# Two attention layers on eight cores: the little query tile first in each round, its high parts made in the same round, low parts in job order

## The chip, the cores and the metric

The kernel runs on the 8 NeuronCores of one Trainium2 chip, as one launch. Each core does the work of one of two batch entries: cores 0 to 3 the first, 4 to 7 the second. The metric is the device time in microseconds (us) of the slowest core. Lower is better.

## The reference

An input x of shape (2, 1024, 128) goes through two layers, with a layer norm after each half:

```python
x = layernorm(x + attention_0(x, wq, wk, wv, wo))     # 16 heads of 64, causal, S = 1024
x = layernorm(x + int8_linear(x, weight_q, weight_scale, bias))
x = layernorm(x + attention_1(x, Wqkv, Wo, ghost))    # ghost is added to the softmax's sum
x = layernorm(x + gated_ternary_ffn(x, w1, w2, h1, h2, w3))
```

The change touches the first attention alone. For every head h and query row it computes

```python
scores = (q @ k.T) * 64 ** -0.5            # masked to keys that are not later than the query
p = exp(scores - max(scores))
out[:, h] = (p @ v) / p.sum(-1)
```

## The kernel before

Each core computes the first attention for all 16 heads and 1024 rows of its batch entry. Heads come in pairs (e = 0, 1), rows in 8 tiles of 128. By causality tile m sees (m + 1) x 128 keys, so tiles are joined to jobs of equal size: a round n is a pair p = n // 4 and i = n % 4, with the BIG tile 7 - i (1024, 896, 768 or 640 keys) and the LITTLE tile i (128, 256, 384 or 512 keys), for both heads of the pair. There are 8 pairs and 32 rounds, and a round always has 1152 keys for each head.

For precision, matrices are split in a high and a low part. Scores take three matmuls (high x low, low x high, high x high), and probabilities are written as two f16 matrices, `hl_job`: the high part and what is left, the low part. The steps of a round, for each size and head, are:

- PE: `scores` (line 798) into PSUM, `big0`/`big1` (two banks each, 0 to 3) or `small0`/`small1` (banks 4 and 5).
- DVE: `negate` (L1116) scales, masks, writes the negated scores to `p_job` in SBUF and makes their row bound, `neg_max`.
- ACT: `exp1`. For BIG it writes the f16 high part (L982) and then the f32 exponential (L984); for LITTLE the f32 exponential alone.
- DVE: step `hi` makes the f16 high part of LITTLE from the f32 one (L1250).
- POOL: step `hi` subtracts, low part = f32 - high part (L602), for both sizes.
- SP: step `hi` issues one DMA transpose for each head (L513), `hl_job` to `pT_job`, 128 x 2304 f16.
- PE: `values` (L805 to L807), three rounds later (LAG = 3), 27 matmuls for each head into PSUM `av0`/`av1`.
- DVE: `normalise` (step `norm1h`, L1144, L1145) divides by the sum and writes `o_first`.

Beside this, a round carries items: work for later rounds that needs a PSUM bank. An item is some matmuls or PE transposes into a bank of a ring, then a copy by ACT to the high part (L898), then a subtraction by DVE to the low part (the remainder, L1026; L1066 for values). In rounds i = 0, 1, 2 of a pair the items are the next pair's weights (`qkw`, 256 columns), its two halves of k, and its two halves of q (512 columns each). In round i = 3 of the first four pairs they are two value items of the second eight heads; the last pair has one output-weight item in i = 1 and in i = 2. All of these use `HEAD_RING = [4, 5]`, the two banks of the LITTLE scores. The first three rounds also carry value items in banks 6 and 7 (`turn`, and `now` items at the end of the round).

The order on every engine is one hand-written list of steps, `PLAN`; each engine walks it and issues what is its own, in that order. `first_heads` writes the part for the first attention. For DVE a step ("rest", ...) marks where the remainder of an item is made; the item's place itself counts for PE and ACT. Before, a round reads: BIG scores, items, values of head 0 (of round n - 3), BIG reductions with the items' remainders between them, step `hi` of the round before, LITTLE scores, values of head 1, BIG exponentials, LITTLE reductions, LITTLE exponentials, `norm1h`.

Waits that matter here: `scores` waits, for both heads first, until the last reduction of its banks is made and until every item that used them is drained (`free`, line 772, on `lo_done`, the count of DVE's remainders). An item in bank 4 or 5 waits for the reductions of the LITTLE scores that stood there (`scored`). POOL's subtraction for LITTLE waits for DVE's high part (`hi_dve`). `negate` of round n waits for POOL's low parts of round n - 2 (`lo_pool`), since `p_job` has two places for each head. SP's transpose waits for the low parts and for the values of round n - 3.

Of the kernel before, what the change touches and what calls it, by code (L numbers as in the profile page):

```python
# [64 lines left out]
ROUNDS = 4 * PAIRS  # L65
# [13 lines left out]
def columns_of(n, size):  # L79

    keys = (tile_of(n, size) + 1) * P
    return slice(0, keys) if size == BIG else slice(WIDTH - keys, WIDTH)


def count_of(n, size, e):

    return 4 * n + 2 * size + e + 1
# [36 lines left out]
def first_heads():  # L124
# [4 lines left out]
    for n in range(ROUNDS + LAG):  # L129
        p, i = divmod(n, 4)  # L130
        m = n - LAG
        if n >= ROUNDS:
            if n == ROUNDS:
                steps.append(("hi", n - 1))
            steps += [("av", m, e) for e in range(2)] + [("norm1h", m)]
            continue
# [7 lines left out]
        steps += [("s1", n, BIG)] + items + turn + values[0]  # L144
        steps += [("neg1", n, BIG, 0)] + [("rest",) + s[1:] for s in items] + [("neg1", n, BIG, 1)]
        steps += [("bounds", 0)] if n == 0 else []
        steps += [("rest",) + s[1:] for s in turn]
        steps += [("hi", n - 1)] if n else []
        steps += [("s1", n, LITTLE)] + values[1] + [("exp1", n, BIG)]
        steps += [("neg1", n, LITTLE, e) for e in range(2)] + [("exp1", n, LITTLE)]  # L150
# [76 lines left out]
def layers_kernel(nc, a, out):  # L227
    with ExitStack() as ctx:
# [192 lines left out]
        def hl_of(n, e):  # L421

            return hl_job[:, 3 * e + n % 3, :]
# [28 lines left out]
        def _(sp):  # L452
# [36 lines left out]
            for step in PLAN:  # L489
# [16 lines left out]
                elif step[0] == "hi":  # L506
                    _, n = step
                    for e in range(2):

                        sp.wait_ge(lo_pool, count_of(n, LITTLE, e))  # L510
                        if n >= 3:
                            sp.wait_ge(av_done, 2 * (n - 3) + e + 1)
                        sp.dma_start(pT_job[:, 3 * e + n % 3, :, :], hl_of(n, e), transpose=True).then_inc(turned_of(n, e), 16)  # L513
# [37 lines left out]
        def _(pool):  # L551
# [39 lines left out]
            for step in PLAN:  # L591
                if step == ("heads_end", 0):
                    slots()
                elif step[0] == "hi":
                    n = step[1]
                    for size in (BIG, LITTLE):
                        for e in range(2):
                            columns = columns_of(n, size)

                            pool.wait_ge(exp_done, count_of(n, size, e))  # L600
                            pool.wait_ge(hi_act if size == BIG else hi_dve, 2 * n + e + 1)
                            nc.gpsimd.tensor_tensor(hl_of(n, e)[:, WIDTH + columns.start:WIDTH + columns.stop],  # L602
                                                    p_of(n, e)[:, columns], hl_of(n, e)[:, columns],
                                                    ALU.subtract).then_inc(lo_pool, 1)
# [23 lines left out]
        def _(pe):  # L628
# [149 lines left out]
            def scores(n, size):  # L778
# [3 lines left out]
                if n % 4 == 0 and size == BIG:  # L782
                    after("q", p, 1)
                if n == 0 and size == BIG:
                    pe.wait_ge(consts, MASKS)
# [107 lines left out]
        def _(act):  # L893
# [75 lines left out]
            for step in PLAN:  # L969
                if step[0] in ("item", "now"):  # L970
                    item(*step[1:])
                elif step[0] == "exp1":
                    _, n, size = step
                    m, columns = tile_of(n, size), columns_of(n, size)
                    for e in range(2):
                        place, bias = p_of(n, e)[:, columns], neg_max[:, e, m:m + 1]
                        act.wait_ge(neg_done, count_of(n, size, e))
                        if size == BIG:
                            if n >= 3:

                                act.wait_ge(turned_of(n, e), 16 * (n // 3))
                            nc.scalar.activation(hl_of(n, e)[:, columns], place, ACT.Exp, scale=-1.0,  # L982
                                                 bias=bias).then_inc(hi_act, 1)
                        nc.scalar.activation(place, place, ACT.Exp, scale=-1.0, bias=bias).then_inc(exp_done, 1)  # L984
# [26 lines left out]
        def _(dve):  # L1011
# [94 lines left out]
            def negate(n, size, e):  # L1106
# [6 lines left out]
                if n >= 2:  # L1113

                    dve.wait_ge(lo_pool, count_of(n - 2, LITTLE, e))
# [246 lines left out]
```

## Time and profile before

| | |
|---|---|
| three runs | 442.3, 438.81, 440.92 us, median 440.92 |
| the profiled execution | 438.23 us |
| its span on core 6, the slowest | 436.4 us (all cores 431.1 to 436.4) |
| PE matmul, weight load | busy 337.9 us (77%), 272.5 us (62%) |
| DVE, ACT, POOL | busy 307.7 (71%), 289.0 (66%), 223.5 us (51%) |
| TensorE clock granted, mean of core 6 | 0.901 |
| first attention, from the first reduction to the last normalisation | about 19 to 235 us |

The span runs from the first to the last instruction of the slowest core; the execution's own time has 1.8 us around it. PE is TensorE's matmul, PEld its weight load, DVE VectorE, ACT ScalarE, POOL GpSimd, SP the engine that issues the DMAs here. A busy time is the time in which at least one instruction of that engine runs. The granted clock is given as a share of 2.4 GHz; 0.5 is 1.2 GHz.

### The profile page before, as it was taken

Reading aid. Unit: us, or ns where it says so; the run is one execution under the profiler, and the core shown is the slowest. Engines: PE = TensorE matmul, PEld = TensorE weight load, DVE = VectorE, ACT = ScalarE, POOL = GpSimd, SP = SyncE. Lnnn points to the kernel's source line nnn. Section 1 sums busy time; section 2 is a strip of 40 time slices with the busy share of each in tenths; the row PEclk is TensorE's granted clock in tenths of the full one; section 3 lists DMA queues with packets and bytes.
Section 4 is the critical chain, followed back from the end, with each engine's and each line's share of the span. In section 5 each row is a group of like instructions: output and inputs, shape, how many; then the busy total and the mean of one; then the engine's idle time right before and its main releaser. Section 6 shows DMA issues by size and latency. Waiting matters only on the chain.

```text
span 436.4 us, 10431 instructions; the slowest of 8 cores (431.1 to 436.4 us)
## 1 busy us (share of the span) xinstructions
PE 337.9 (77%) x3833; PEld 272.5 (62%) x3833; DVE 307.7 (71%) x810; ACT 289.0 (66%) x426; POOL 223.5 (51%) x187
## 2 busy tenths in 40 slices
PE   3776988888889888988556994175899997779593
PEld 2554666666667676767456984154776666668593
DVE  1577898968888979896812879845677777727542
ACT  2469899978989999998701436337677777617342
POOL 3008687885889998998950002004366666810000
PEclk9969899989999999998957998559899999959798
DMA  6324599998999999999995001072487978840000
GB/s 153 84 60 110 132 181 204 176 223 201 192 199 169 219 226 232 197 218 224 187 237 140 0 2 48 0 253 72 91 149 150 150 139 150 174 106 0 0 2 12
DMA packets 214386, 59.62 MB, mean 137 GB/s; under 512 B 203712, under 2 KB 212800, under 8 KB 214336
## 3 DMA queue, kind: packets, MB, share of 16 engines
q1 hardware_dynamic: 214336, 58.96, 69.8%
q8 instruction: 31, 0.51, 0.6%
q14 instruction: 19, 0.16, 0.1%
HBM read 8.48 MB, written 0.13 MB: 20 GB/s over the span
## 4 chain that ended last, share of the span: by engine, by line
PE 28%; ACT 21%; DVE 19%; issue 10%; DMA 10%; POOL 8%; SPq 2%; DVEq 0%; POOLq 0%; ACTq 0%
POOL hl_job L602 7%; DMA pT_job<-hl_job 7%; PE big L798 5%; ACT hl_two L993 4%; ACT probs L994 4%; ACT p_job L984 3%; ACT v_all L898 3%; DVE probs L1130 3%; DVE p_job L1116 3%; ACT hl_job L982 2%; DMA pT_two<-hl_two 2%; PE small L641 2%; PE big L641 2%; DVE v_all L1066 2%; DVE k_lo L1026 2%
## 5 line engine op out<-in xcount | busy, mean ns | idle before, releaser
L602 POOL TENSOR_TENSOR hl_job<-p_job,hl_job 128x128 f16<-128x128 f32 (+7 forms) x128 | 160.3, 1290 | 35.8 <-DVE hl_job L1250 21.3
L984 ACT ACTIVATE p_job<-p_job,neg_max 128x128 f32<-128x128 f32 (+7 forms) x128 | 92.1, 763 | 0.8 <-DVE neg_max L1116 0.8
L615 POOL TENSOR_TENSOR hl_two<-probs,hl_two 128x1024 f16<-128x1024 f32 (+1 forms) x32 | 52.6, 1652 | 63.8 <-DVE hl_two L1239 31.2
L805 PE MATMUL av<-v_all,pT_job 128*128 128x65 f16 x576 | 63.9, 199 | 14.5 <-DMA pT_job<-hl_job 13.8
L1116 DVE CUSTOM_DVE_ANT_0 p_job<-big,mask 128x1024 f32<-128x1024 f32 (+3 forms) x64 | 64.8, 1018 | 10.8 <-PE big L798 10.1
L805 PEld LDWEIGHTS av<-v_all,pT_job 128*128 128x128 f16 x576 | 54.9, 100 | 27.8 <-issue 25.7
L982 ACT ACTIVATE hl_job<-p_job,neg_max 128x1024 f16<-128x1024 f32 (+3 forms) x64 | 63.0, 984 | 8.9 <-DVE neg_max L1116 6.2
L806 PE MATMUL av<-v_all,pT_job 128*128 128x64 f16 x576 | 63.8, 200 | 0.0
L807 PE MATMUL av<-v_all,pT_job 128*128 128x65 f16 x576 | 63.6, 198 | 0.0
L807 PEld LDWEIGHTS av<-v_all,pT_job 128*128 128x128 f16 x576 | 55.8, 103 | 0.0
L806 PEld LDWEIGHTS av<-v_all,pT_job 128*128 128x128 f16 x576 | 55.5, 101 | 0.1
L1066 DVE SCALAR_TENSOR_TENSOR v_all<-av,v_scale,v_all 128x512 f16<-128x512 f32 x24 | 17.6, 749 | 24.1 <-ACT v_all L898 24.1
L798 PE MATMUL small<-k_lo,q_hi 64*128 64x256 f32 (+2 forms) x64 | 13.7, 412 | 21.1 <-DVE k_lo L1026 7.5
L994 ACT ACTIVATE probs<-probs,neg_max 128x1024 f32<-128x1024 f32 (+1 forms) x32 | 29.0, 923 | 0.0
L1116 DVE CUSTOM_DVE_ANT_0 p_job<-small,mask 128x128 f32<-128x128 f32 (+3 forms) x64 | 28.5, 483 | 0.0
L1250 DVE TENSOR_REDUCE hl_job<-p_job 128x128 f16<-128x128 f32 (+3 forms) x64 | 28.0, 479 | 0.5 <-ACT p_job L984 0.5
L805 PE MATMUL av<-v_all,pT_two 128*128 128x65 f16 x192 | 22.5, 200 | 4.9 <-DMA pT_two<-hl_two 3.6
L805 PEld LDWEIGHTS av<-v_all,pT_two 128*128 128x128 f16 x192 | 18.3, 101 | 10.6 <-DVE o_second L1161 6.9
L798 PE MATMUL big<-k_lo,q_hi 64*128 64x512 f32 (+2 forms) x128 | 22.8, 436 | 1.6 <-DVE q_lo L1026 1.6
L993 ACT ACTIVATE hl_two<-probs,neg_max 128x1024 f16<-128x1024 f32 x16 | 18.4, 1150 | 7.3 <-DVE neg_max L1130 5.3
L1130 DVE CUSTOM_DVE_ANT_0 probs<-big,slot_mask 128x1024 f32<-128x1024 f32 x16 | 19.5, 1216 | 4.9 <-PE big L643 4.9
L806 PE MATMUL av<-v_all,pT_two 128*128 128x64 f16 x192 | 22.3, 200 | 0.0
(380 smaller groups left out, 936.9 us busy)
## 6 DMA issues: line engine op xcount, KB each, us to landing
h_nat<-in_L_ffn_h_w SPq DMA_DIRECT2D x2, 1024.0 KB, 10.3
pT_job<-hl_job SPq DMA_TRANSPOSE x64, 4.9
w_qk<-in_L_attn_Wqkv_w SPq DMA_DIRECT2D x2, 512.0 KB, 4.4
w_nat<-in_L_ffn_w_w SPq DMA_DIRECT2D x3, 256.0 KB, 6.9
x_tok<-in_x SPq DMA_DIRECT2D x2, 256.0 KB, 4.2
w_qk<-in_L_attn_wq SPq DMA_DIRECT2D x8, 64.0 KB, 3.1
w_qk<-in_L_attn_wk SPq DMA_DIRECT2D x8, 64.0 KB, 4.0
w_vo<-in_L_attn_wv SPq DMA_DIRECT2D x1, 512.0 KB, 6.7
```

The lines of the kernel that those rows point to most:

```text
L602: nc.gpsimd.tensor_tensor(hl_of(n, e)[:, WIDTH + columns.start:WIDTH + columns.stop], p_of(n, e)[:, columns], hl_of(n, e)[:, columns], ALU ...
L615: nc.gpsimd.tensor_tensor(part_of(h, m, 1), probs[:, h % 2, SLOT_KEYS[m]], part_of(h, m, 0), ALU.subtract).then_inc(pl_done, 1)
L798: last = mm((big, small)[size][e][:, lo:lo + cols], wq[side][r, m * P:(m + 1) * P], wk[side][r, lo:lo + cols], start=first, stop=final)
L805: mm(out, ph, v[:, 0:D + 1], start=start, stop=False)
L806: mm(out[:, 0:D], ph, v[:, D + 2:VW], start=False, stop=False)
L807: return mm(out, pl, v[:, 0:D + 1], start=False, stop=stop)
L982: nc.scalar.activation(hl_of(n, e)[:, columns], place, ACT.Exp, scale=-1.0, bias=bias).then_inc(hi_act, 1)
L984: nc.scalar.activation(place, place, ACT.Exp, scale=-1.0, bias=bias).then_inc(exp_done, 1)
L993: nc.scalar.activation(part_of(h, 0, 0), place, ACT.Exp, scale=-1.0, bias=bias).then_inc(ph_act, 1)
L994: nc.scalar.activation(place, place, ACT.Exp, scale=-1.0, bias=bias).then_inc(exp_done, 1)
L1116: nc.vector.tensor_tensor_reduce(out=p_of(n, e)[:, columns], in0=(big, small)[size][e][:, 0:keys], in1=mask[:, S - keys:S], scale=-SCALE, ...
L1130: nc.vector.tensor_tensor_reduce(out=probs[:, h % 2, SLOT_KEYS[m]], in0=(big, small)[m][h % 2][:, :], in1=masked, scale=-SCALE, scalar=-MA ...
```

## The change

In `first_heads` a round now reads: LITTLE scores, values of head 0, LITTLE reductions, LITTLE exponentials, BIG scores, BIG reduction and exponentials of head 0, items, values of head 1, BIG reduction and exponentials of head 1, the items' remainders, step `hi` of the same round, `norm1h`. Step `exp1` names one head. POOL makes the low parts in the order BIG of head 0, LITTLE of head 0, LITTLE of head 1, BIG of head 1 (`LOW_ORDER`), and who waits for all low parts of a head waits for the count that fits this order (`low_parts_until`). Counts of scores, reductions and exponentials put LITTLE first (`count_of`). The `hi` step after the last round goes.

```diff
--- before.py
+++ after.py
@@ -82,9 +82,17 @@
     return slice(0, keys) if size == BIG else slice(WIDTH - keys, WIDTH)
 
 
+LOW_ORDER = ((BIG, 0), (LITTLE, 0), (LITTLE, 1), (BIG, 1))
+
+
+def low_parts_until(n, e):
+
+    return 4 * n + (2 if e == 0 else 4)
+
+
 def count_of(n, size, e):
 
-    return 4 * n + 2 * size + e + 1
+    return 4 * n + 2 * (size == BIG) + e + 1
 
 
 def item_of_head(h):
@@ -130,8 +138,6 @@
         p, i = divmod(n, 4)
         m = n - LAG
         if n >= ROUNDS:
-            if n == ROUNDS:
-                steps.append(("hi", n - 1))
             steps += [("av", m, e) for e in range(2)] + [("norm1h", m)]
             continue
         if p + 1 < PAIRS:
@@ -141,13 +147,12 @@
             items = {1: [("item", "wo", (0, 0), "AD", HEAD_RING)], 2: [("item", "wo", (0, 1), "AD", HEAD_RING)]}.get(i, [])
         values = [[("av", m, e)] if m >= 0 else [] for e in range(2)]
         turn = [("item", "wv", (0, j), "AD", VALUE_RING) for j in range(2)] if n == 0 else early[3 * n - 1:3 * n + 1] if n < 3 else []
-        steps += [("s1", n, BIG)] + items + turn + values[0]
-        steps += [("neg1", n, BIG, 0)] + [("rest",) + s[1:] for s in items] + [("neg1", n, BIG, 1)]
+        steps += [("s1", n, LITTLE)] + values[0] + [("neg1", n, LITTLE, e) for e in range(2)]
+        steps += [("exp1", n, LITTLE, e) for e in range(2)] + [("s1", n, BIG), ("neg1", n, BIG, 0), ("exp1", n, BIG, 0)]
+        steps += items + turn + values[1] + [("neg1", n, BIG, 1), ("exp1", n, BIG, 1)]
+        steps += [("rest",) + s[1:] for s in items]
         steps += [("bounds", 0)] if n == 0 else []
-        steps += [("rest",) + s[1:] for s in turn]
-        steps += [("hi", n - 1)] if n else []
-        steps += [("s1", n, LITTLE)] + values[1] + [("exp1", n, BIG)]
-        steps += [("neg1", n, LITTLE, e) for e in range(2)] + [("exp1", n, LITTLE)]
+        steps += [("rest",) + s[1:] for s in turn] + [("hi", n)]
         if m >= 0:
             steps.append(("norm1h", m))
         if n == 0:
@@ -507,7 +512,7 @@
                     _, n = step
                     for e in range(2):
 
-                        sp.wait_ge(lo_pool, count_of(n, LITTLE, e))
+                        sp.wait_ge(lo_pool, low_parts_until(n, e))
                         if n >= 3:
                             sp.wait_ge(av_done, 2 * (n - 3) + e + 1)
                         sp.dma_start(pT_job[:, 3 * e + n % 3, :, :], hl_of(n, e), transpose=True).then_inc(turned_of(n, e), 16)
@@ -593,15 +598,14 @@
                     slots()
                 elif step[0] == "hi":
                     n = step[1]
-                    for size in (BIG, LITTLE):
-                        for e in range(2):
-                            columns = columns_of(n, size)
-
-                            pool.wait_ge(exp_done, count_of(n, size, e))
-                            pool.wait_ge(hi_act if size == BIG else hi_dve, 2 * n + e + 1)
-                            nc.gpsimd.tensor_tensor(hl_of(n, e)[:, WIDTH + columns.start:WIDTH + columns.stop],
-                                                    p_of(n, e)[:, columns], hl_of(n, e)[:, columns],
-                                                    ALU.subtract).then_inc(lo_pool, 1)
+                    for size, e in LOW_ORDER:
+                        columns = columns_of(n, size)
+
+                        pool.wait_ge(exp_done, count_of(n, size, e))
+                        pool.wait_ge(hi_act if size == BIG else hi_dve, 2 * n + e + 1)
+                        nc.gpsimd.tensor_tensor(hl_of(n, e)[:, WIDTH + columns.start:WIDTH + columns.stop],
+                                                p_of(n, e)[:, columns], hl_of(n, e)[:, columns],
+                                                ALU.subtract).then_inc(lo_pool, 1)
                 elif step[0] in ("exp2", "cast2"):
                     if step[0] == "exp2" and step[2] == 1:
                         continue
@@ -779,9 +783,9 @@
 
                 p, m = n // 4, tile_of(n, size)
                 side, keys = p % 2, (m + 1) * P
-                if n % 4 == 0 and size == BIG:
+                if n % 4 == 0 and size == LITTLE:
                     after("q", p, 1)
-                if n == 0 and size == BIG:
+                if n == 0 and size == LITTLE:
                     pe.wait_ge(consts, MASKS)
                 for e in range(2):
                     if n:
@@ -970,18 +974,17 @@
                 if step[0] in ("item", "now"):
                     item(*step[1:])
                 elif step[0] == "exp1":
-                    _, n, size = step
+                    _, n, size, e = step
                     m, columns = tile_of(n, size), columns_of(n, size)
-                    for e in range(2):
-                        place, bias = p_of(n, e)[:, columns], neg_max[:, e, m:m + 1]
-                        act.wait_ge(neg_done, count_of(n, size, e))
-                        if size == BIG:
-                            if n >= 3:
-
-                                act.wait_ge(turned_of(n, e), 16 * (n // 3))
-                            nc.scalar.activation(hl_of(n, e)[:, columns], place, ACT.Exp, scale=-1.0,
-                                                 bias=bias).then_inc(hi_act, 1)
-                        nc.scalar.activation(place, place, ACT.Exp, scale=-1.0, bias=bias).then_inc(exp_done, 1)
+                    place, bias = p_of(n, e)[:, columns], neg_max[:, e, m:m + 1]
+                    act.wait_ge(neg_done, count_of(n, size, e))
+                    if size == BIG:
+                        if n >= 3:
+
+                            act.wait_ge(turned_of(n, e), 16 * (n // 3))
+                        nc.scalar.activation(hl_of(n, e)[:, columns], place, ACT.Exp, scale=-1.0,
+                                             bias=bias).then_inc(hi_act, 1)
+                    nc.scalar.activation(place, place, ACT.Exp, scale=-1.0, bias=bias).then_inc(exp_done, 1)
                 elif step[0] == "exp2":
                     _, h, m = step
 
@@ -1112,7 +1115,7 @@
                 dve.wait_ge(mx_done, count_of(n, size, e))
                 if n >= 2:
 
-                    dve.wait_ge(lo_pool, count_of(n - 2, LITTLE, e))
+                    dve.wait_ge(lo_pool, low_parts_until(n - 2, e))
                 nc.vector.tensor_tensor_reduce(out=p_of(n, e)[:, columns], in0=(big, small)[size][e][:, 0:keys],
                                                in1=mask[:, S - keys:S], scale=-SCALE, scalar=-MASKED, op0=ALU.add,
                                                op1=ALU.min, accum_out=neg_max[:, e, m:m + 1]).then_inc(neg_done, 1)
```

## Rows read from the trace of the kernel before

**Rows 1.** Stretches, core 6 (us; busy PE, PEld, DVE, ACT, POOL; PEclk, DMA, GB/s).

```profile
53.85:77.86 24.01, 20.69 (x309) 16.23 (x310) 21.80 (x56) 22.18 (x31) 20.00 (x17) 1.00 1.26 197
172.33:193.77 21.44, 19.09 (x305) 15.12 (x306) 19.31 (x53) 20.32 (x29) 19.80 (x16) 1.00 1.19 216
193.77:217.53 23.76, 16.56 (x284) 13.73 (x283) 18.55 (x51) 20.12 (x28) 22.00 (x19) 0.92 1.12 200
217.53:234.82 17.29, 9.82 (x162) 9.02 (x162) 2.54 (x9) 0.00 (x0) 6.85 (x12) 0.51 0.99 188
196.90:200.30 3.40, 3.06 (x35) 2.80 (x37) 1.46 (x7) 3.07 (x5) 3.40 (x3) 0.51 1.26 287
```

**Rows 2.** Chain that ended last, within 170 to 190 us (start, us, what).

```profile
170.71 1.63 PE big L798 x12
...
179.64 0.69 DVE k_lo L1026
180.33 0.14 issue
180.47 0.62 PE small L798 x6
...
182.02 1.26 PE big L798 x12
...
186.44 0.79 PE small L798 x6
...
188.17 1.29 PE big L798 x12
```

**Rows 3.** Waits, six middle pairs (who, released by: us, times, longest).

```profile
POOL hl_job L602 <- DVE hl_job L1250: 14.0, 9, 4.3
...
PE small L798 <- DVE k_lo L1026: 6.4, 6, 1.4
...
PE small L798 <- DVE q_lo L1026: 4.3, 6, 0.7
```

**Rows 4.** Order of time on DVE, big reductions of three sizes (start, us, what).

```profile
172.33 1.22 DVE L1116 CUSTOM_DVE_ANT_0 p_job<-big,mask 128x1024 f32<-128x1024 f32 x1 [0.30 <-PE big L798]
...
177.11 1.08 DVE L1116 CUSTOM_DVE_ANT_0 p_job<-big,mask 128x896 f32<-128x896 f32 x1
...
183.31 0.96 DVE L1116 CUSTOM_DVE_ANT_0 p_job<-big,mask 128x768 f32<-128x768 f32 x1 [0.35 <-PE big L798]
```

**Rows 5.** Order of time on ACT, exponentials and copies of one pair.

```profile
150.62 0.36 ACT L898 ACTIVATE qkT_hi<-small 128x256 fp32r<-128x256 f32 x1
151.34 1.15 ACT L982 ACTIVATE hl_job<-p_job,neg_max 128x1024 f16<-128x1024 f32 x1 [0.36 <-DVE neg_max L1116]
...
153.44 1.14 ACT L982 ACTIVATE hl_job<-p_job,neg_max 128x1024 f16<-128x1024 f32 x1
...
156.62 1.28 ACT L898 ACTIVATE k_hi<-small 128x512 fp32r<-128x512 f32 x2 [0.42 <-PE small L643]
157.80 1.03 ACT L982 ACTIVATE hl_job<-p_job,neg_max 128x896 f16<-128x896 f32 x1
...
159.74 1.04 ACT L982 ACTIVATE hl_job<-p_job,neg_max 128x896 f16<-128x896 f32 x1
...
163.73 0.93 ACT L982 ACTIVATE hl_job<-p_job,neg_max 128x768 f16<-128x768 f32 x1
...
165.53 0.94 ACT L982 ACTIVATE hl_job<-p_job,neg_max 128x768 f16<-128x768 f32 x1
```

**Rows 6.** Chain that ended last, end of the first attention.

```profile
215.59 1.95 ACT p_job L984 x3
...
226.96 5.40 DMA pT_job<-hl_job
```

**Rows 7.** Order of time on PE around 197 us.

```profile
197.24 0.22 PE L805 MATMUL av<-v_all,pT_job 128*128 128x65 f16 x1 [2.03 <-DMA pT_job<-hl_job]
...
198.82 1.11 PE L798 MATMUL big<-k_lo,q_hi 64*128 64x512 f32 x4
```

## The prediction

> **What bounds the kernel now.** I read the busy shares first, then the stretches, then the chain, then the waits, then single instructions. Only the first attention is touched, so the stretches [rows 1] come first: a pair of heads (four rounds) takes 24.01 us where half-1 value items ride along and 21.44 us later, and in both ACT is busy for over nine tenths (22.18 and 20.32 us), POOL for 20.00 and 19.80, DVE and PE for about 20. No engine has more than two or three microseconds to give in a pair; a gain in the middle is small by nature, while a wait that keeps the engines from overlapping costs at once.
>
> Which wait ends last shows in the chain [rows 2]. In rounds 1 and 2 of a pair it runs: DVE's second remainder of the items (0.69), 0.14 of hand-over, little scores (0.62), one set of value matmuls (180.47 + 0.62 to 182.02: 0.93), big scores (1.26), and round again. The reason is a bank: the projection items borrow the two PSUM banks of the little scores, and `scores` waits for the remainders of the items (`free`) before it writes them. The waits say it in total: PE waited 10.7 us in twelve turns for k_lo and q_lo ahead of the little scores [rows 3]. The round is a loop through that bank: scores, items, ACT's copy, DVE's remainder, scores. Now the copy stands ahead of the exponentials on ACT and the remainders between DVE's two reductions, so it closes in about 6 us.
>
> POOL's wait for DVE's high parts, 14.0 us in nine turns [rows 3], is what the change addresses.
>
> **The change part by part.**
>
> *High parts in the same round, low parts in job order.* The same two DVE reductions and four POOL subtractions per round are issued, only earlier; no instruction is added. POOL's 14.0 us go, and SP may send the first transpose of a job two subtractions earlier (one little, one big). What is late next is not POOL: in the middle, POOL works on what ACT gives it, and ACT is the busier engine. I cost this at 0 inside the rounds. At the end it is worth something (below). SP's own order: the 512 KB load of the second values now stands ahead of job 30's transposes instead of job 29's; nothing else passes it.
>
> *Little tile first, and the items behind the big scores.* Here the loop through the bank changes, and this is the main term. In the new order, PE does little scores, value matmuls, big scores, items, value matmuls. ACT does the little exponentials, both big exponentials of head 0, and only then the copies of the items. DVE does both big reductions, then the remainders. The next round's little scores still wait for those remainders, and PE takes instructions in order, so the next big scores wait behind them. The loop now holds what used to run beside it:
> little scores + value matmuls + big scores + DVE's reduction for head 0 + ACT's two exponentials for head 0 + the copies + the last remainder + hand-over.
>
> Its pieces: little scores to the start of big ones 1.55 us (256 columns) or 1.73 (384), from the starts in [rows 2]; big scores 1.63 (1024 keys), 1.26 (768), 1.29 (640), and 1.45 as an estimate between them for 896 [rows 2]; reductions 1.22, 1.08 and 0.96 [rows 4]; two exponentials, from one head's start to the other's, 2.10, 1.94 and 1.80 for 1024, 896 and 768 keys [rows 5], about 1.5 for 640 by the same fall; copies 0.36 for the weights item, 1.28 for two projections [rows 5]; remainder 0.69 (about 0.4 for the half-size item), hand-over 0.14 [rows 2].
> - Round 0 of a pair: 1.55 + 1.63 + 1.22 + 0.14 + 2.10 + 0.36 + 0.40 + 0.14 = 7.5.
> - Round 1: 1.55 + 1.45 + 1.08 + 0.14 + 1.94 + 1.28 + 0.69 + 0.14 = 8.3.
> - Round 2: 1.73 + 1.26 + 0.96 + 0.14 + 1.80 + 1.28 + 0.69 + 0.14 = 8.0.
> - Round 3 with two value items: 1.90 + 1.29 + 0.84 + 0.14 + 1.5 + 1.3 + 0.69 + 0.14 = 7.8; without items PE goes on after 1.90 + 1.29 + 0.93 = 4.1.
>
> A pair with value items takes 31.6 us, one without 27.9. Six pairs lie between 53.85 and 193.77 us, 139.9 us in all (the first and the last of the six stand in [rows 1]); they become 3 x 31.6 + 3 x 27.9 = 178.5, **+38.6**. The other engines fit inside: 22 us of ACT in 31.6, 20 in 27.9. Of the POOL wait that goes nothing is left to gain here, since POOL now waits for a slower ACT.
>
> The first pair has the same loop, three rounds with more value items before it. I take 2 us for each of them, from the (31.6 - 24.0) / 4 of the next pair: **+6** (0 to 10). The last pair has one output-weight item in rounds 1 and 2 and none else: 4.1 + 7.6 + 7.4, and 7.2 to the last exponential, 26.3, or 23.1 from the first big reduction, against 23.76 [rows 1]: **-0.7**.
>
> *The end.* From the last exponential (215.59 + 1.95 = 217.54) to the end of the last normalisation it takes 17.3 us [rows 1, 6]: SP has a queue of transposes, and the last is issued at 226.96 and lands 5.40 us later. With longer rounds the queue is empty, and the high and low little parts are already made. There remain one big low part (about 1.3; POOL's mean in that stretch is 22.00 / 19 = 1.16 [rows 1]), the transpose 5.40, value matmuls 1.6 at the low clock [rows 7], hand-overs and the normalisation 0.9: 9.2. **-8.1**. If the load ahead of job 30 delays its transposes, up to 4 us of it are lost.
>
> Sum at full clock: 38.6 + 6 - 0.7 - 8.1 = **+36**.
>
> *The clock.* In the middle of before, PE is granted 1.00 (2.4 GHz) in pairs in which it is busy for 19.09 of 21.44 us; in the stretch after the last exponential, with 9.82 of 17.29, it is granted 0.51 (1.2 GHz) [rows 1]. One pause of 2.03 us ahead of value matmuls was followed on this core by a stretch at 0.51 [rows 1, 7]. In the new rounds PE stands still from the end of its second value matmuls to the next little scores: in round 1, 8.3 less 3.0 of scores and matmuls, 1.65 of items (estimate from their share in the rounds of now) and 0.93, so 2.7 us, and 2.3 to 3 in the others. At the low level the loop's PE part costs more: value matmuls 1.58 (197.24 to 198.82 [rows 7]) for 0.93, and by the same ratio 5.1 for the 3.0 of scores and value matmuls together (an estimate): 2.1 us a round. Rounds with such a pause: 12 + 9 + 2 = 23. Bounds: 0 to 48 us. The pause comes back every round and is longer than the 2.03 that was followed by the low level, but in a round at 1.2 GHz the work of PE is longer and the pause shorter. I take half, **+24**.
>
> The Trainium skill has a rule on this that speaks against the change ("TensorE: Matmul & The Clock Gate", section "HAM oscillation — how this bites in real kernels"): a loop in which PE does little and then waits in every turn falls back to the lower clock and starts each turn cold. By that every round would be at 1.2 GHz, 48 us in place of 24, which is the third rival.
>
> Sum: 438.23 (this execution's own time, 436.4 of span and 1.8 around it) + 36 + 24 = 498. The median of before is 440.92, 2.7 above the profiled execution, so a median of **501** for the new kernel.
>
> **The rivals.**
> 1. *The loop through the bank, full clock.* As above, but PE keeps 2.4 GHz: 438.2 + 36 + 2.7 = 477. For it: a single pause of 2 us cost before little. Against: here there is one each round.
> 2. *The waits overlap (the other side).* If the next round's little scores start right after the value matmuls, the POOL wait that goes decides: the pairs fall to ACT's busy time, 3 x 22.2 + 3 x 20.3 = 127.5 against 139.9, and the end gives its 8.1: 438.2 - 12.4 - 8.1 + 2.7 = 420. It decides if the remainders of the items come within some 2.6 us of the big scores' end, as long as PE has items and value matmuls to do. The lines say 5.2 (1.08 + 0.14 + 1.94 + 1.28 + 0.69), and the waits of now show PE standing at this very bank, so I hold it for unlikely.
> 3. *Every round at 1.2 GHz.* 438.2 + 36 + 48 + 2.7 = 525.
> 4. *Part of the loop is hidden*, say ACT reaches the copies a microsecond or two earlier than the lines say: rounds of 6.5 to 7 us, 445 to 464.
>
> **How the numbers follow.** The forecast 0.55, rival 1 0.20, rival 3 0.12, rival 4 0.08, rival 2 0.05. The forecast's own range is 485 to 515. To leave out no more than 2 in 10 the range takes in rivals 1 and 3, the clock's two bounds: 464 to 528. Rivals 2 and a rest make faster 0.05 and same 0.02 (1% is about what a measurement can tell here); all else is slower, 0.93.
>
> **What would show it.** Right: PE's longest wait in total is ahead of the little scores, released by DVE's remainders (k_lo, q_lo, v_all), 2 to 3 us a time; ACT's copies of items stand right behind an exponential of head 0; pairs of about 32 and 28 us, longer still where the clock reads 0.5; POOL's wait for the DVE high parts gone as an end of the chain; under 10 us from the last exponential to the last normalisation. Wrong: pairs of 21 us or less, a chain through POOL or SP in the middle, or no new wait of PE at that bank.

## The result, and the profile after

The changed kernel takes 502.77 us (median of six, 500.63 to 511.22) against 440.67 us for the kernel before beside it (six, 438.81 to 443.85): a ratio of 1.1389 (95% interval [1.1349, 1.1429]), slower by 14%. Three of its six runs fell in a slower state, with a lower clock on the cores of one die, so the ratio, like those below, leaves such runs out. The profiled execution took 501.95 us, with a span of 500.2 us on core 1. All that follows is from that core unless another is named.

The stretches come first again, cut where those of before were: at the first big reductions of pairs, at the end of the last exponential, at the end of the last normalisation. This is the view of windows, after; the columns are those of [rows 1].

```profile
61.27:97.27 36.00, 25.50 (x309) 19.79 (x310) 21.92 (x57) 21.90 (x31) 20.15 (x16) 0.83 0.73 134
...
232.12:260.44 28.32, 20.66 (x306) 16.26 (x307) 19.48 (x54) 20.53 (x30) 20.09 (x17) 0.94 0.88 152
260.44:287.81 27.37, 19.82 (x321) 16.58 (x321) 17.93 (x48) 19.07 (x26) 19.90 (x17) 0.81 1.08 210
287.81:298.29 10.48, 4.77 (x98) 4.29 (x94) 1.42 (x6) 0.00 (x1) 7.36 (x13) 0.75 0.63 114
```

ACT, DVE and POOL do the same microseconds of work as in [rows 1] (21.90, 21.92 and 20.15 for 22.18, 21.80 and 20.00), but in a pair of 36.00 us instead of 24.01. Nothing became more expensive on those three engines; they stand still more. PE's busy time grows with the lower clock (25.50 for 20.69 at 0.83). Laid side by side, before on its core 6:

| stretch | before | after | difference | forecast |
|---|---|---|---|---|
| up to the first big reduction of the second pair | 53.85 | 61.27 | +7.4 | +6 |
| the six middle pairs | 139.9 | 199.2 | +59.3 | +38.6, and 22 of the clock's 24 |
| the last pair | 23.8 | 27.4 | +3.6 | -0.7, and 2 of the clock's 24 |
| last exponential to last normalisation | 17.3 | 10.5 | -6.8 | -8.1 |

The clock's 24 us belong to the 23 rounds that the forecast counts, 21 of them in the six middle pairs and two in the last. The sum of the differences is +63.5, and the spans differ by 63.8: the whole loss lies in the first attention.

Which wait ends last shows in the waits of the six middle pairs (61.27 to 260.44 us, after; who, released by: us, times, longest):

```profile
POOL hl_job L606 <- ACT p_job L987: 72.2, 24, 4.2
PEld small L802 <- issue: 56.8, 21, 3.3
ACT hl_job L985 <- DVE neg_max L1119: 55.8, 24, 3.9
DVE p_job L1119 <- PE big L802: 46.2, 25, 3.4
...
PE small L802 <- DVE k_lo L1029: 15.0, 6, 2.7
PE small L802 <- DVE q_lo L1029: 14.4, 6, 2.6
POOL hl_job L606 <- DVE hl_job L1253: 10.1, 14, 1.4
```

The largest number is not the cause. Read the releasers as a ring: POOL waits for ACT, ACT for DVE's reductions, DVE for PE's big scores, and PE ahead of its little scores for DVE's remainders k_lo and q_lo, 29.4 us in these twelve turns where [rows 3] had 10.7, and 15.9 us in six more turns for those of the weights and the values (qkT_lo and v_all). The wait that the change was about, POOL for DVE's high part, went from 14.0 to 10.1 us only, and POOL's share of the chain is now 2% of the span, for 8% before.

The chain shows the ring closed. Two turns of it, rounds 25 and 26, from little scores to little scores (the chain that ended last, after; start, us, what):

```profile
236.52 0.62 PE small L802 x6
...
238.06 2.31 PE big L802 x12
240.39 0.98 issue
241.37 0.10 DVE neg_max L1119
241.49 1.04 ACT hl_job L985
...
243.38 0.58 ACT k_hi L902
...
244.66 0.69 DVE k_lo L1029
245.35 0.14 issue
245.48 0.79 PE small L802 x6
...
247.20 1.29 PE big L802 x12
...
251.25 0.49 ACT q_hi L902
...
252.44 0.69 DVE q_lo L1029
253.13 0.14 issue
253.27 0.97 PE small L802 x6
```

On this path each piece starts only when the one before it has ended, so their times add up. (The 0.98 of "issue" is DVE's big reduction, whose accumulator is read at 241.37.) Round 25 takes 245.48 - 236.52 = 8.96 us and round 26 takes 7.79. ACT's order of time in round 25 shows where the copy stands:

```profile
241.49 1.04 ACT L985 ACTIVATE hl_job<-p_job,neg_max 128x896 f16<-128x896 f32 x1 [2.77 <-DVE neg_max L1119]
242.44 1.03 ACT L987 ACTIVATE p_job<-p_job,neg_max 128x896 f32<-128x896 f32 x1
243.38 1.06 ACT L902 ACTIVATE k_hi<-small 128x512 fp32r<-128x512 f32 x2
```

ACT stood still for 2.77 us, then did both exponentials of head 0, and then the copy on which the bank depends.

### The profile page after: what moved, and what is told of

It reads as the page before. It is cut to its first block, busy times and chain, and to the rows that moved or that the text cites. A ratio compares the mean times of both kernels' runs of the same rounds, so it can differ in the third digit from the quotient of the medians.

```text
span 500.2 us, 10430 instructions; the slowest of 8 cores (492.5 to 500.2 us)
## 1 busy us (share of the span) xinstructions
PE 362.4 (72%) x3833; PEld 292.4 (58%) x3833; DVE 308.6 (62%) x810; ACT 287.6 (57%) x426; POOL 224.0 (45%) x187
## 4 chain that ended last, share of the span: by engine, by line
PE 38%; ACT 22%; DVE 17%; issue 16%; DMA 3%; POOL 2%; DVEq 0%; SPq 0%; POOLq 0%; ACTq 0%
PE big L802 12%; PE small L802 5%; ACT p_job L987 5%; PE av L809 3%; ACT hl_two L996 3%; ACT probs L997 3%; ACT hl_job L985 3%; PE av L811 3%; PE av L810 2%; DVE k_lo L1029 2%; DVE v_all L1069 2%; DVE probs L1133 2%; ACT v_all L902 2%; DVE p_job L1119 2%; DMA pT_two<-hl_two 2%
## 5 line engine op out<-in xcount | busy, mean ns | idle before, releaser
L606 POOL TENSOR_TENSOR hl_job<-p_job,hl_job 128x1024 f16<-128x1024 f32 (+7 forms) x128 | 160.8, 1283 | 105.4 <-ACT p_job L987 85.1
L987 ACT ACTIVATE p_job<-p_job,neg_max 128x1024 f32<-128x1024 f32 (+7 forms) x128 | 94.4, 765 | 28.6 <-DVE neg_max L1119 28.5
L809 PE MATMUL av<-v_all,pT_job 128*128 128x65 f16 x576 | 70.1, 207 | 6.0 <-DMA pT_job<-hl_job 5.0
L809 PEld LDWEIGHTS av<-v_all,pT_job 128*128 128x128 f16 x576 | 58.4, 105 | 20.4 <-issue 15.2
L810 PE MATMUL av<-v_all,pT_job 128*128 128x64 f16 x576 | 69.9, 207 | 0.0
L811 PE MATMUL av<-v_all,pT_job 128*128 128x65 f16 x576 | 69.8, 206 | 0.0
L802 PE MATMUL small<-k_lo,q_hi 64*128 64x256 f32 (+2 forms) x64 | 15.9, 480 | 65.2 <-DVE k_lo L1029 17.5
L811 PEld LDWEIGHTS av<-v_all,pT_job 128*128 128x128 f16 x576 | 59.6, 108 | 0.0
L810 PEld LDWEIGHTS av<-v_all,pT_job 128*128 128x128 f16 x576 | 59.3, 107 | 0.2
L802 PEld LDWEIGHTS small<-k_lo,q_hi 64*128 64x128 f32 x64 | 7.6, 211 | 69.7 <-issue 67.6
L802 PE MATMUL big<-k_lo,q_hi 64*128 64x512 f32 (+2 forms) x128 | 28.1, 528 | 0.2 <-DVE neg_max L1119 0.2
L809 PE MATMUL av<-v_all,pT_two 128*128 128x65 f16 x192 | 22.5, 200 | 5.4 <-DMA pT_two<-hl_two 4.2
L802 PE MATMUL big<-k_hi,q_lo 64*128 64x512 f32 (+2 forms) x128 | 23.9, 460 | 0.0
L645 PE MATMUL av<-wvT_lo,xT_hi 128*128 128x512 f32 x24 | 11.3, 472 | 15.8 <-DVE v_all L1069 9.7
```

The source lines that it names most:

```text
L802: last = mm((big, small)[size][e][:, lo:lo + cols], wq[side][r, m * P:(m + 1) * P], wk[side][r, lo:lo + cols], start=first, stop=final)
L809: mm(out, ph, v[:, 0:D + 1], start=start, stop=False)
L810: mm(out[:, 0:D], ph, v[:, D + 2:VW], start=False, stop=False)
L811: return mm(out, pl, v[:, 0:D + 1], start=False, stop=stop)
```

## The experiments

All are edits of the changed kernel, in `first_heads` unless another place is named, except the two with the kernel before named in them. `B` and `L` stand for BIG and LITTLE in the diffs, `B0` for BIG of head 0, a bare `exp1 L` for both heads. Each ratio is to the kernel before, run beside that kernel; 441 us, about its time, turns a difference of ratios into microseconds.

**Where the copies and remainders stand.** The theory: the loop through the borrowed bank makes the time, since ACT's copies stand behind exponentials and DVE's remainders behind both reductions. The rival: the little tile first is slow by itself. Three kernels move the two links of the loop.

```diff
- exp1 L; s1 B; neg1 B0; exp1 B0; items + turn; values[1]; neg1 B1; exp1 B1; rest items
+ exp1 L; s1 B; items + turn; neg1 B0; exp1 B0; rest items; values[1]; neg1 B1; exp1 B1
```

> Bank theory: the changed kernel's time sits in PE's wait for the two banks of the little scores, because ACT's copies of the items stand behind the exponentials of head 0 and DVE's remainders behind both big reductions. With only these two put back (copies ahead of the big exponentials, remainders between the two reductions), and all else as changed, a round closes in 5 to 6.4 us: 425 to 445 us, and PE's pauses ahead of the little scores fall under 1 us. Order theory (little scores and value matmuls ahead of the big scores delay everything behind them, whatever the items do): 480 or more.

445.79 us, 1.0054 [1.0010, 1.0098]. By the two ratios 59 of 61 us came back ((1.1389 - 1.0054) x 441) by moving two things in the list of steps, with the little tile still first: the order as such costs nothing near the loss, and the rival falls. The time is a hair above the theory's range. Its six middle pairs (windows, this kernel, core 2):

```profile
58.47:197.96 139.49, 119.96 (x1830) 94.11 (x1830) 121.06 (x325) 128.59 (x180) 119.19 (x95) 1.00 1.14 200
```

139.5 us, as the 139.9 of before, and the clock is 1.00 throughout. PE's waits for k_lo and q_lo are back at 7.0 and 4.3 us.

```diff
+ exp1 L; s1 B; items + turn; neg1 B0; exp1 B0; values[1]; neg1 B1; exp1 B1; rest items
```

> Only ACT's copies put back ahead of the big exponentials; DVE's remainders stay behind both reductions. Bank theory: the loop then runs through two reductions and two remainders and no exponential: rounds of 6.2, 6.8, 6.5 and 6.5 us (4.1 without items) for 7.5, 8.3, 8.0 and 7.8, pairs of 26.0 and 23.6, with pauses too short to cost much clock: 445 to 458 us. If ACT's copies are not what holds the loop (only DVE's place does): 490 to 505. Order theory: 480 or more.

452.17 us, 1.0177 [1.0116, 1.0239]. With the remainders still behind both reductions, all but 5 us of that gain remain ((1.0177 - 1.0054) x 441): ACT's place for the copy carries most of the loss, DVE's place for the remainder little. In the six middle pairs alone the remainders are worth some 10 us (149.3 against 139.5, medians of the eight cores).

```diff
+ exp1 L; items + turn; rest items; s1 B; neg1 B0; exp1 B0; values[1]; neg1 B1; exp1 B1
```

> As changed, but the items stand between the first value matmuls and the big scores, with copies ahead of the big exponentials and remainders ahead of the big reductions, so the banks are drained while PE makes the big scores. Bank theory: no wait of PE at these banks is left, a pair is bound by ACT's 20 to 22 us or by the transposes: 415 to 432 us, faster than both kernels. Order theory: the big scores come 1.65 us later still: 500 or more.

485.87 us, 1.0917 [1.0862, 1.0972]: a plain miss of my expectation. The waits of this kernel from 60 to 240 us (core 7, granted clock 0.89) tell why:

```profile
ACT hl_job L985 <- DVE neg_max L1119: 48.2, 22, 3.1
...
PE small L645 <- DVE neg_max L1119: 26.3, 15, 2.8
...
DVE k_lo L1029 <- ACT k_hi L902: 16.7, 7, 2.9
DVE q_lo L1029 <- ACT q_hi L902: 16.0, 11, 2.4
```

The items (L645) now wait for the little reductions that must empty the bank first, and those stand on DVE behind the work of the round before; then the copy, then the remainder, and only then the big reduction. It is the same bank, waited for at its other end. In the first of the three kernels PE makes the big scores while the little reductions empty the bank.

**The clock by itself.** A step keeps PE busy in the pause: 38 matmuls of 128 x 128 x 128 whose result is read by nobody.

```diff
- items + turn + values[1] + neg1 B1 ...
+ items + turn + values[1] + (warm n, where there are items and n >= 4) + neg1 B1 ...
+ warm n: wait norm_done >= n - LAG; 38 x mm(unused columns of the other av bank)
```

> The changed kernel with 38 more matmuls (128 x 128 x 128, f16, result read by nobody) on PE in each pause of rounds 4 to 30 that has items, so that PE is busy and the order of everything else stays. Forecast's split (36 us from the loop, 24 from the clock): the granted clock stays at 1.00 in the first attention and the time falls by 18 to 30, to 473 to 485 us. If the clock costs nothing there (it is the loop alone): 500 to 510. If the clock costs all of it that one half of the bounds left out: 455 to 470.

482.63 us, 1.0856 [1.0799, 1.0913]. With more work on PE the kernel became faster, by 23.5 us from the two ratios ((1.1389 - 1.0856) x 441; give or take 3 by their intervals). The windows of this kernel (core 4): the first and the last of the six middle pairs, and all six:

```profile
62.24:93.65 31.41, 29.21 (x461) 24.53 (x462) 21.92 (x56) 21.92 (x31) 20.43 (x17) 1.00 0.78 159
211.42:238.89 27.47, 25.47 (x419) 21.37 (x420) 19.48 (x53) 20.56 (x30) 20.15 (x17) 1.00 1.13 175
62.24:238.89 176.65, 164.03 (x2631) 137.69 (x2632) 121.84 (x325) 126.78 (x179) 118.67 (x95) 1.00 0.89 161
```

At full clock the loop can be read alone: 31.4 and 27.5 us for a pair, 176.65 for six (176.6 to 176.7 on all eight cores).

**The value matmuls as part of the loop.** In the new order both sets stand in front of something urgent: head 0's between little and big scores, head 1's ahead of the next little scores.

```diff
- s1 L; values[0]; neg1 L; ... items + turn; values[1]; neg1 B1; exp1 B1; rest items
+ s1 L; neg1 L; ... items + turn; values[0] + values[1]; neg1 B1; exp1 B1; rest items
```

> The changed kernel with one edit: the first value matmuls stand behind the items with the second. Copies and remainders stay late. Bank theory: the value matmuls (0.93 to 1.6 us) leave the loop and fill the pause: 27 rounds lose 0.93 each, 25 us, and pauses of 1.4 to 2 us cost little clock, 10 to 20 more of the 24: 458 to 472 us. Order theory counts the value matmuls as delay of the big scores too and gives the same 25, but not the clock's part: 475 to 480. If the value matmuls were not on the path: 495 to 505.

460.7 us, 1.0434 [1.0372, 1.0497]: 42 us back with copies and remainders as late as in the changed kernel. Each round's loop is shorter by one value set: the six middle pairs take 158.0 us (core 6, clock 0.95), 18.6 less than with the filled pause, where 21 rounds at 0.93 us make 19.5. These matmuls now run in the pause, so most of the clock comes back too (0.94 on the mean from 60 to 240 us, for 0.83 in the changed kernel).

```diff
- exp1 L; s1 B; neg1 B0; exp1 B0; items + turn; values[1]; ...
+ exp1 L; s1 B; items + turn; neg1 B0; exp1 B0; rest items; values[0] + values[1]; neg1 B1; exp1 B1
```

> Little tile first, high parts in the same round, low parts in job order; copies and remainders early as in the first experiment, and both sets of value matmuls behind the items, so that PE works through the time in which the banks are drained (items 1.65 + value matmuls 1.9 against copy 0.7 and remainder 0.8). Bank theory: no pause of PE at the banks in the middle, rounds of 5.1 to 6 us set by ACT. If ACT is then the bound: 424 to 434 us. If the queue of transposes on SP is the bound (2.6 to 2.8 us each, 64 of them): 435 to 446. Order theory: above 446.

438.48 us, 0.9938 [0.9898, 0.9978], with both cures: a little faster than the kernel before. Its windows on core 1 are a middle pair, the last pair and the end:

```profile
171.87:193.11 21.24, 19.21 (x313) 15.69 (x314) 19.05 (x56) 20.48 (x30) 20.08 (x17) 1.00 1.30 216
193.11:214.59 21.48, 14.78 (x273) 12.70 (x269) 16.75 (x46) 19.49 (x27) 21.45 (x19) 0.95 1.13 191
214.59:234.64 20.05, 9.31 (x165) 8.41 (x162) 2.43 (x9) 0.00 (x0) 6.10 (x11) 0.54 1.05 171
```

The time lies in the range expected if the transposes bound it. In the middle ACT is busy for 20.48 of 21.24 us. What the last pair gains (21.48 for 23.76) the end gives back (20.05 for 17.29), for the transposes queue on SP again.

**The other parts of the change.** POOL's order:

```diff
- LOW_ORDER = B0, L0, L1, B1;  low_parts_until: 4n + 2, 4n + 4
+ LOW_ORDER = B0, B1, L0, L1;  low_parts_until: 4n + 3 + e        (on the kernel above)
```

> The same with POOL's low parts in the old order (both big ones, then both little ones) and the counts that fit it. If job order is worth something by itself, the first transpose of a job goes some 2 us later and the time is 3 us or more above the run with job order; if the transposes are bound by their own rate, within 2 us of it.

440.67 us, 0.9982 [0.9946, 1.0017]: 2.2 us above the kernel above, the intervals overlap. Inconclusive; the order of the low parts is worth little at most.

```diff
- ... rest turn; hi n
+ ... rest turn; hi n - 1                                          (on the same kernel)
```

> As the run with the value matmuls last and early copies and remainders, but DVE's high parts of the little tile in the next round again, as before the change. If POOL's wait for them (14 us in the six middle pairs of before) is on the path: 6 us or more above the run with the high parts in the same round. If ACT or the transposes bound the rounds: within 3 us of it.

494.32 us, 1.1214 [1.1171, 1.1258], 56 us above: far outside both. The waits from 60 to 240 us (core 2):

```profile
POOL hl_job L608 <- DVE hl_job L1255: 54.7, 17, 4.6
DVE p_job L1121 <- POOL hl_job L608: 48.3, 35, 2.4
...
PE small L647 <- DVE neg_max L1121: 35.5, 18, 3.4
```

DVE waits for POOL and POOL for DVE. With LITTLE first, the reduction that needs `p_job` free of the low parts of round n - 2 stands at the head of a round, only just behind the high parts of that same round. So the new order of tiles can't do without the earlier high parts. What they, or POOL's job order, would be worth in the old order of tiles was not run.

**The end.** Each job's transpose is halved: only the high part goes through it, and the values use that half twice.

```diff
- dma_start(pT_job[:, slot, :, :], hl_of(n, e), transpose=True)
+ dma_start(pT_job[:, slot, 0:9, :], hl_of(n, e)[:, 0:WIDTH], transpose=True)
- values: pT_job[:, slot, 9 + k, :]
+ values: pT_job[:, slot, k, :]
```

On the kernel with both cures:

> The run with the value matmuls last, with only the high half of each job transposed (128 x 1152 in place of 128 x 2304); the low parts' matmuls read the high half, so they keep their number and time and the low parts are left out of the values. If the queue of transposes bounds that kernel: 8 to 18 us less, 421 to 431 us, and the end of the first attention comes within 10 us of the last exponential. If ACT or the banks bound it: 434 to 440.

427.99 us, 0.9722 [0.9670, 0.9773], some 9.5 us below the kernel with both cures by the ratios: its time hung on the transposes, as expected, and the end is where: 10.0 us (core 6) for 20.05, while the six middle pairs take 136.2 us with either (medians of the eight cores). And on the kernel before:

> The kernel before with the same half left out of the transposes. If the transposes bounded only its end: 7 to 10 us less, 433 to 436. If they bounded its middle too: 12 to 20 less, 423 to 431. If they bounded nothing: within 2 us of 442.

427.08 us, 0.9696 [0.9636, 0.9756]. The time falls in the range given for "middle too", but the windows (core 7; a middle pair, the last one, the end) put most of it at the end:

```profile
169.38:190.82 21.44, 19.09 (x305) 15.11 (x306) 19.31 (x53) 20.60 (x30) 20.04 (x17) 1.00 0.62 113
190.82:212.90 22.08, 17.63 (x314) 14.85 (x314) 18.37 (x51) 19.98 (x28) 20.77 (x18) 0.92 0.76 136
212.90:222.98 10.08, 5.89 (x137) 5.45 (x134) 2.53 (x9) 0.00 (x0) 8.05 (x13) 0.83 0.50 111
```

The end falls from 17.29 to 10.08 us, the last pair by 1.7, the six middle ones by 3.5 in all, and the pair shown here not at all. Transposes bound the end of the old order and cost its middle little. That is why the changed kernel, whose slow rounds leave SP's queue empty, gets 6.8 us back there.

Last, SP's load of the second values, which the change had moved ahead of job 30's transposes, goes behind the last ones, on the kernel with both cures:

```diff
- sp.wait_ge(filled, c.item); load_values(1)
+ w_vo_free = c.item
+ (at heads_end) sp.wait_ge(filled, w_vo_free); load_values(1)
```

> The run with the value matmuls last, with the 512 KB load of the second values behind the last transposes instead of among them. If the queue of transposes bounds the end: 3 to 6 us less than that run, 432 to 436 us, the fastest of all that compute the whole. If not: 437 to 440.

437.58 us, 0.9895 [0.9842, 0.9949]: the fastest kernel of these that computes the whole, about 1% below before. Against the kernel without the move it is 0.4%, some 2 us where 3 to 6 were expected, at overlapping intervals, so by the time the cost of the load stays open. The traces show a part of it: from the last exponential to the last normalisation the eight cores take 14.9 to 16.6 us with the move and 17.0 to 20.1 without.

## Why the prediction was right, and where its steps were off

**The loop through the bank** was the main term, and the experiments show it, not only the waits: the first kernel with early copies and remainders undoes it, and 59 us go, the clock's share among them. Its size, +38.6 us for six pairs, can be held against the kernel with the filled pause, where the clock is full: 176.65 - 139.9 = +36.8, with pairs of 31.4 and 27.5 us for the 31.6 and 27.9 worked out. There rounds 24 to 27 take (core 4) 7.39, 8.13, 7.96 and 3.98 us from big reduction to big reduction, for 7.5, 8.3, 8.0 and 4.1. In the changed kernel single pieces were off in both directions. Round 25 took 8.96 us for 8.3, with its big scores at the low clock, and round 26 took 7.79 for 8.0. In round 25 the copies came 1.89 us after the first exponential for 1.94, and both took 0.95 (243.38 to the next start, 244.33) for 1.28: the two halves follow each other faster than in the row chosen.

**The clock** was put at +24 us between 0 and 48, and the filled pause measures 23.5. The granted level is 0.81 to 0.94 in the pairs of after, a mean over stretches at 1.2 and at 2.4 GHz. It falls behind pauses as in this row (order of time on PE, after), 1.5 us after which the big scores take 2.31 us instead of some 1.45:

```profile
236.52 0.38 PE L802 MATMUL small<-k_lo,q_hi 64*128 64x256 f32 x2 [3.24 <-DVE qkT_lo L1029]
...
245.48 0.45 PE L802 MATMUL small<-k_lo,q_hi 64*128 64x384 f32 x2 [2.04 <-DVE k_lo L1029]
...
247.13 0.62 PE L802 MATMUL big<-k_lo,q_hi 64*128 64x512 f32 x4
```

The granted clock reads 1.00 from 236.52 to 238.06 and 0.56 from there to 240.40. A round later, behind a pause of 2.04 us, it reads 1.00 from 245.48 to 248.50, and the big scores take 1.29. Rival 3, every round at 1.2 GHz, is out: the direction was the forecast's, the extent half of the rival's. Taking the middle of two bounds was a choice, though, and no row of before could have told 24 from 10 or 40; that it came so close is luck. It fits the slowest core alone, which makes the time. On that core the six middle pairs take 199.2 us, 22.5 more than with the filled pause; on the other seven cores of the same execution they take 191.3 to 195.3, 15 to 19 more. The Trainium skill ("TensorE: Matmul & The Clock Gate", section "A second HAM failure mode: psum-queue depth-cycling") tells of a kernel that cycles through PSUM banks in each iteration, with short idle times of PE between groups of matmuls, where the clock swings between its two levels; the trace agrees, with stretches at both levels and 0.82 to 0.94 on the mean in the six pairs. The Trainium skill's rule that the prediction held against the change, each turn starting cold, does not fit: both turns above start at 1.00.

**The end** was mis-sized: 10.5 us for 9.2, a saving of 6.8 for 8.1. The step that failed is the sentence that the little low parts are already made and one big one remains. The chain of after at the end:

```profile
287.09 0.73 ACT p_job L987
287.82 3.62 POOL hl_job L606 x3
...
291.77 4.06 DMA pT_job<-hl_job
```

Job order puts the two little subtractions between the two big ones, so three stand behind the last exponential, 3.62 us for the 1.3 allowed. The transpose gave part of it back (4.06 for 5.40, in an empty queue). Both were to be had: the order from the diff, the time from a transpose with less traffic (the fastest of before landed after 3.9 us).

**The last pair** was mis-sized: +3.6 us for -0.7 and 2 of clock. Its clock is 0.81, and ACT in round 29 ran with a backlog that the sum hadn't (order of time on ACT, after):

```profile
264.84 1.93 ACT L987 ACTIVATE p_job<-p_job,neg_max 128x1024 f32<-128x1024 f32 x3
266.68 1.03 ACT L985 ACTIVATE hl_job<-p_job,neg_max 128x896 f16<-128x896 f32 x1
```

Round 29's reduction was made at 265.5 (its accumulator is read at 265.48), but its exponential began at 266.68, behind those of round 28 and round 29's little ones, with no idle time ahead of it. With the pauses filled the same backlog is there, and the pair takes (windows, filled pause, core 4):

```profile
238.89:264.18 25.29, 21.11 (x381) 18.46 (x380) 17.76 (x48) 19.09 (x26) 19.93 (x17) 0.93 1.15 200
```

So some 2 of the 3.6 us are the clock's, as forecast, and the term that failed is the full-clock sum of this pair: 25.29 - 23.76 = +1.5 for -0.7, with round 29 at 10.0 us for 7.6. The split is rough, since the pair differs by up to 2 us between cores. That the backlog makes the 10.0 is read from the rows and was not tried.

**The first pair**, +7.4 for +6, lies within its 0 to 10, but its reason, the same loop, holds at most in part: with early copies and remainders this stretch still ends at 58.47 us, 4.6 behind before, and what makes these was not found. **POOL's wait**, costed at 0, holds in its result: its 14.0 us did not go but became 10.1 of the same and 72.2 for ACT, and none of it bounded the rounds. The forecast's "gone" was right of the chain and too strong of the engine.

Of the signs to look for, the wait ahead of the little scores came at 2.4 to 2.9 us a turn on the mean, and the copies stand behind head 0's exponentials. "Under 10 us" at the end missed with 10.48. Rivals 1, 2 and 4 fall by the time alone. (The pieces of rival 2 add up to 5.1 us, not 5.2, which changes nothing.)

That the median lands within 2 us of 501 owes something to luck as well. The four stretches miss by +1.4, -1.3, +2.3 and +1.3 us, 3.7 in all, and the 2.7 us added for the distance between the profiled execution of before and its median happened to cover most of that; the changed kernel's profiled execution, at 501.95, lies no such distance below its median.

Of the 0.6 and 1.0% by which the two kernels with both cures beat the kernel before, the first can't be placed in single profiles: the stretches shown sum to no gain. The second, with the late load, can, by the medians of the eight cores: 2.0 us more up to the second pair, then 2.1, 3.0 and 1.6 less in the six middle pairs, the last pair and the end, 4.7 of some 435 in all. Why each of them is shorter was not tried.

## What to carry to other kernels

When a scratch bank serves two users in one round, write down the loop through it (fill, copy, remainder, refill) and count every instruction that stands in front of each link on its in-order engine: moving an instruction that frees the bank behind others puts their whole time into the round, though no engine does more work. Move the links that free it, not the users: here the places of two kinds of step in one list were worth 59 us. And when such a loop opens pauses on PE, price the loop at full clock first and the clock as a term of its own, with both ends kept.

## What the runs showed of the hardware that was not expected

Useless matmuls can pay: 38 small ones in the pause of each round with items returned 23.5 us, by holding the granted clock at 1.00 for all six middle pairs.

The transposes hold SP itself, halved ones for less time. All 64 of them in the kernel before, in the changed kernel, and in the kernel before with halved ones (issue on SP, ns: least, median, most):

```profile
L513 SPq DMA_TRANSPOSE pT_job<-hl_job x64: 1843/2427/6598, 37.4 to 227.0; - x64
```

```profile
L518 SPq DMA_TRANSPOSE pT_job<-hl_job x64: 1811/2158/4196, 36.5 to 291.8; - x64
```

```profile
L513 SPq DMA_TRANSPOSE pT_job<-hl_job x64: 1227/1292/2361, 37.3 to 217.5; - x64
```

The least times compare the sizes best (1.84 and 1.23 us), as halved transposes also meet an emptier queue. The queue behind one SP sets the end of the old order. By the medians, 589,824 bytes (128 x 2304 of f16) in 2.427 us are 243 GB/s, and in the 2.158 us of the changed kernel 273, an estimate that takes SP's issue for the transfer. The Trainium skill ("DMA: Bandwidth & Descriptors", section "Latency and other measured facts") gives 261 GB/s for a transpose whose middle dimension is not contiguous and about 350 to 400 for a contiguous one; the two medians lie 7% below and 5% above the first figure, and which case this is was not tried.
